# Turning the keys by quadrant products one step earlier, into the banks of x and v

### What is the reference?

```python
q, k, v = jnp.split(x @ qkv_w.T + qkv_b, 3, axis=-1)          # 8 heads of 16
q = (jax.nn.elu(q) + 1.0) / math.sqrt(E)
k = jax.nn.elu(k) + 1.0
...
log_lambda_cum = jnp.clip(jnp.cumsum(log_lambdas, axis=1), -50.0, 50.0)
k_decayed = k * jnp.exp(-log_lambda_cum)
q_decayed = q * jnp.exp(log_lambda_cum)
memory_state = jnp.cumsum(jnp.einsum('blhe,blhf->blhef', k_decayed, v), axis=1)
k_sum_decayed = jnp.cumsum(k_decayed, axis=1)
num = jnp.einsum('blhe,blhef->blhf', q_decayed, memory_state)
den = jnp.einsum('blhe,blhe->blh', q_decayed, k_sum_decayed)[..., None] + 1e-06
out = (num / den).reshape(Bsz, Lsz, D) @ out_w.T + out_b
```

### What does the change do?

k is turned by products with 64 x 64 quadrants of the identity, four to a tile, where one transpose of the whole tile did it. The turned halves (channels 0 to 63 and 64 to 127) go to the first 192 columns of two banks, those of x and v, which are now neighbours in one tensor. Group n = c + 1 is turned at the end of step c, between `inter(c)` and `turn(c - 1)`, and ScalarE copies it between two of the squares there. The turn waits for the clip, and the next `make_v` waits for the copy of the turned k in place of the clip.

```diff
-        bankX = ps("bankX", [P, 512])
-        bankVS = ps("bankVS", [P, 3, 512])
-        bankV = bankVS[:, 0, :]
-        bankS = bankVS[:, 1:3, :]
+        bankXVS = ps("bankXVS", [P, 4, 512])
+        bankX = bankXVS[:, 0, :]
+        bankV = bankXVS[:, 1, :]
+        bankS = bankXVS[:, 2:4, :]
...
+        kt_ps = bankXVS[:, 0:2, 0:TILES * C]
...
                 if g > 0:
                     pe.wait_ge(s_vc, g)
-                    pe.wait_ge(s_clip, g)
+                    pe.wait_ge(s_kt, g)
...
             def turn_k(g):
+
                 pe.wait_ge(s_k, g + 1)
+                pe.wait_ge(s_clip, g + 1)
                 for j in range(TILES):
-                    mm = pe.transpose(xqk_ps[:, P * j:P * j + P], k[g % GROUPS][:, P * j:P * j + P], cst_of["ident"])
+                    for half in (0, 1):
+                        for hh in (0, 1):
+                            ch = slice(C * hh, C * hh + C)
+                            x0 = P * j + C * half
+                            mm = pe.matmul(kt_ps[C * half:C * half + C, hh, C * j:C * j + C], k[g % GROUPS][ch, x0:x0 + C],
+                                           cst_of["ident"][ch, ch], start=True, stop=True, skip_group_check=True)
                 mm.then_inc(s_ktps, 1)
...
             for c in STEPS:
                 n, m, a, e = c + 1, c - 1, c + 2, c - 2
                 new, ahead = n < N_GROUPS, a < N_GROUPS
-                if c > 0:
-                    turn_k(c)
                 if new:
                     make_v(n)
                     make_q(n)
...
                 inter(c)
+                if new:
+                    turn_k(n)
                 if 0 <= m:
                     turn(m)
...
             def copy_ktok(g):
                 act.wait_ge(s_ktps, g + 1)
-                act.activation(ktok[g % GROUPS][:, :, :], xqk_ps.rearrange("p (t n) -> p t n", t=TILES),
-                               ACT.Copy).then_inc(s_kt, 1)
+                act.activation(ktok[g % GROUPS][:, :, :].rearrange("p t (b e) -> p b t e", b=2),
+                               kt_ps.rearrange("p b (t e) -> p b t e", t=TILES), ACT.Copy).then_inc(s_kt, 1)
...
-                if c > 0:
-                    copy_ktok(c)
                 if 0 <= e:
                     copy_turned(e)
...
                 if 0 <= e:
                     act.wait_ge(s_oc, e + 1)
-                    square(e, oc[e % GROUPS], (1, 2)).then_inc(s_osq, 1)
+                    square(e, oc[e % GROUPS], (1,))
+                if new:
+                    copy_ktok(n)
+                if 0 <= e:
+                    square(e, oc[e % GROUPS], (2,)).then_inc(s_osq, 1)
```

### Where does the old version spend its time?

The page is one execution under the profiler, slowest core; times in us unless marked ns, Lnnn a source line. Parts: engine busy times, 40 slices in busy tenths (PEclk is TensorE's granted clock), DMA queues, the critical chain, the costliest instruction groups (busy, mean ns, idle before and its releaser), DMA issues.

```text
span 246.6 us, 13782 instructions
## 1 busy us (share of the span) xinstructions
PE 224.0 (91%) x5750; PEld 170.2 (69%) x5750; DVE 185.4 (75%) x847; ACT 163.4 (66%) x474; POOL 165.6 (67%) x311
## 2 busy tenths in 40 slices
PE   3687899999999999999999999999999999998810
PEld 1344576787787878778787877878787787877710
DVE  1468766558888787977888788787878878686791
ACT  2343755777777777777777777777777767675742
POOL 7044330373977797797779779777977977754564
PEclk9999999999999999999999999999999999999975
DMA  5910221112133123313322221222133112111024
GB/s 138 292 25 23 64 66 58 40 45 66 36 77 90 53 76 78 93 42 85 82 69 65 71 74 61 77 80 77 53 85 83 54 49 56 53 47 41 16 55 96
DMA packets 26307, 17.20 MB, mean 70 GB/s; under 512 B 3459, under 2 KB 25603, under 8 KB 26245
## 3 DMA queue, kind: packets, MB, share of 16 engines
q1 hardware_dynamic: 25828, 16.12, 23.7%
q10 hardware_dynamic: 416, 0.20, 0.3%
HBM read 6.47 MB, written 4.72 MB: 45 GB/s over the span
## 4 chain that ended last, share of the span: by engine, by line
PE 86%; POOL 3%; DVE 2%; DMA 2%; issue 1%; ACT 1%; SPq 1%; POOLq 0%; DVEq 0%; ACTq 0%
PE bankVS L361 14%; PE bankN L417 13%; PE bankX L506 7%; PE bankX L513 7%; PE bankVS L472 6%; PE bankVS L496 6%; PE bankST L439 5%; PE bankX L537 5%; PE bankX L483 5%; PE bankN L402 4%; PE bankVS L454 4%; PE bankVS L366 3%; DMA wts<-in_weights 2%; PE bankVS L469 2%; POOL rn L1037 1%
## 5 line engine op out<-in xcount | busy, mean ns | idle before, releaser
L620 ACT ACTIVATE A<-bankVS 128x512 f32<-128x512 f32 x72 | 43.0, 597 | 28.4 <-PE bankVS L366 25.5
L1055 POOL TENSOR_TENSOR rn<-ve,minus_half 128x3 f32<-128x3 f32 x24 | 22.6, 942 | 48.3 <-DVE ve L806 48.3
L361 PE MATMUL bankVS<-qbd,k 64*64 64x256 f32 x576 | 45.4, 385 | 0.1
L417 PE MATMUL bankN<-vp,A 64*64 64x17 f32 x2304 | 41.1, 206 | 0.0
L417 PEld LDWEIGHTS bankN<-vp,A 64*64 64x64 f32 x2304 | 39.4, 135 | 2.0
L1060 POOL TENSOR_SCALAR xn<-h,rn 128x128 f32<-128x128 f32 x72 | 32.0, 457 | 2.5
L813 DVE TENSOR_TENSOR S<-bankST,cst 128x136 f32<-128x136 f32 x64 | 18.6, 291 | 19.6 <-PE bankST L439 19.6
L796 DVE BATCH_NORM_STATS2 stat<-h 128x6 f32<-128x128 f32 x144 | 32.1, 276 | 0.1
L1048 POOL TENSOR_SCALAR y<-h,sc,rn 128x128 f32<-128x128 f32 x59 | 29.7, 515 | 2.1
L1069 POOL TENSOR_TENSOR tt<-oc,scale 128x384 f32<-128x384 f32 x22 | 22.2, 1011 | 13.2 <-ACT oc L667 12.8
L1032 POOL TENSOR_TENSOR rr<-ms,minus_half 128x3 f32<-128x3 f32 x24 | 20.5, 853 | 6.7 <-DVE ms L852 6.7
(11 more groups left out here) (133 smaller groups left out, 512.0 us busy)
## 6 DMA issues: line engine op xcount, KB each, us to landing
qbd<-q SPq DMA_DIRECT2D x92, 48.0 KB, 2.3
result<-y SPq DMA_DIRECT2D x46, 96.0 KB, 2.3
h<-in_txt SPq DMA_DIRECT2D x32, 96.0 KB, 3.0
h<-in_txt SPq DMA_DIRECT2D x16, 64.0 KB, 2.8
pix<-in_patches SPq DMA_DIRECT2D x1, 512.0 KB, 6.9
h<-himg SPq DMA_DIRECT2D x7, 64.0 KB, 2.0
pix<-in_patches SPq DMA_DIRECT2D x1, 384.0 KB, 5.6
wts<-in_weights SPq DMA_DIRECT2D x1, 324.0 KB, 5.2
```

Source lines behind the costliest of these rows:

```text
L361: pe.matmul(sc_ps[C * half:C * half + C, hh, :], k[r][ch, x0:x0 + C], qbd[r][ch, :, x0:x0 + C], start=True, stop=False, skip_group_check=True)
L417: mm = pe.matmul(nd_ps[rows_of(half, hh), half, c0:c0 + W1E], A[j][tok, hh, h4, :], vp[r][tok, j, HB * hh + h4, :], start=False, stop=(j = ...
L620: act.activation(A[j][:, :, :, :].rearrange("p b h l -> p b (h l)"), sc_ps, ACT.Relu).then_inc(s_A, 1)
```

### How long did it take before?

| | before |
|---|---|
| time, median of 3 (lowest to highest) | 248.72 us (248.6 to 250.04) |
| profiled execution | 248.41 us, span 246.6 us |
| TensorE (PE) busy | 224.0 us, 91% of the span |
| VectorE (DVE) busy | 185.4 us, 75% |
| ScalarE (ACT) busy | 163.4 us, 66% |
| GpSimd (POOL) busy | 165.6 us, 67% |
| granted TensorE clock, mean | 0.981 |

### What happened to the run time?

New time over old: 1.0729, so slower.

| | before | after |
|---|---|---|
| time, median of 4 (lowest to highest) | 249.38 us (248.6 to 250.93) | 268.11 us (266.37 to 269.61) |
| ratio, 95% interval | | 1.0729 [1.0675, 1.0784] |
| profiled execution | 248.41 us, span 246.6 us | 269.61 us, span 267.7 us |
| TensorE busy | 224.0 us, 91% | 232.7 us, 87% |
| TensorE products in the records | 5750 | 6254 |

The change makes the kernel 7% slower, 18.7 us. The profiled execution of after was the slowest of its four, so the spans differ by 21.1 us.

A forecast was written before the change was run, and what follows sets the result against it. TensorE was taken to bound the kernel (86% of the chain of waits); +0.26 us a step over 22 steps, +5.8 us, less 0.5 us in the last step, gave 254.0 us, 250.5 to 257.5 in 8 cases of 10.

The forecast's parts named there:

- the copy of the turned k would no longer be hidden: Before v: v now waits for ScalarE's 0.49 us copy, with only the turn of the output (0.46 us) between.
- the direction: Whole kernel: slower, 254.0 us predicted; chance of slower by over 1% put at 0.77.
- The size of that term: v's wait for the copy: 0.19 us a step, within v starting at about 129.78 instead of 129.50, +0.28 us.
- the q product would give back 0.04 us: After v in each step: the q product makes up about 0.04 us of v's later start.
- The clip wait: Before the turn of k: it starts at 128.67, once the clip (to 128.62) is done; 0.02 us taken.
- quadrant products cost about the same as transposes: Turn of k on TensorE: twelve quadrant products 0.46 us against three whole-array turns 0.39 us, about 0.07 us a step more.
- the last step would gain 0.5 us: End of the run: the last step no longer sits waiting for its own copy, -0.5 us.
- The rival: Turn of k: copy starts sooner and is covered, whole-array switch saved, 247.5 us; faster by over 1% given 0.07.

### Why the time came out slower, and slower than predicted

The main cause of the 18.7 us is that half of the turned k was put into the bank of the v product. That makes v wait for ScalarE's copy of it, and with it came a wait of the turn for the clip (VectorE's limiting of the summed decay, which reads the same bank). With the turned k in banks that nobody reads at that time, and neither wait, the kernel took 251.1 us, 0.6% above the kernel before. Putting back v's wait alone gave 261.3 us, +10.2 us; putting back the clip wait alone gave 258.1 us, +7.0 us. The changed kernel took 268.1 us.

- **That the copy of the turned k would no longer be hidden, and the direction: right.** The prediction said that only the turn of the output would lie between the turn of k and the v product, and that this was too short. It is what the trace shows: 21 waits, 9.8 us in total.
- **The size of that term: wrong, 0.19 us a step taken, 0.51 us measured.** This is the step that failed first. The prediction counted 1.11 us from the start of the turn of k to the start of v, of which 0.92 us were covered by the two quadrant rows; it is 1.38 us (109.88 to 111.26). The modelled end of the turn and the start of the copy came 0.08 us later than taken. Above all, v started 0.25 us after the copy had ended, where 0.06 us was taken. That 0.06 us was read from the q product of the kernel before, which was not really held by the copy: it was queued behind the running v product and would have started then anyway. In the kernel without the waits q, which there waits for no copy, came 0.80 us after v, later than the 0.74 us of the kernel before. With the wait put last among v's waits 0.15 us were left, so 0.1 us of the 0.25 us was a further, already met wait behind the blocking one. And what covers the copy was overrated: without waits the two quadrant rows together take 0.81 us (102.87 to 103.68), not 0.92 us. This one boundary gives 0.57 us; over the three kinds of step, and to the next v product, it is 0.51 us.
- **That the q product would give back 0.04 us: wrong.** It came 0.77 us after v instead of 0.74 us. (The prediction's 0.26 us over 22 steps is 5.7 us, too, where it says 5.8.)
- **The clip wait: wrong by a factor of ten, 0.02 us taken, 0.23 us measured.** One boundary of the trace was read, where the clip ended 0.03 us before the turn would have started. The steps come in three kinds, and in the other two it ended 0.04 and 0.19 us after that moment. And the turn started 0.15 us after the clip's end (109.73 to 109.88), not 0.05 us.
- **That quadrant products cost about the same as transposes (0.07 us a step more): nearly right in their own time, wrong in what they bring along.** They hold TensorE for 0.35 us against 0.39 us, and without the waits the step was 0.08 us shorter, not longer. But the program has 504 more products on TensorE, each with a weight load, and 50 instruction packets of 16 KB where there were 46 (46 also with the three transposes moved to the new place). In every kernel with quadrant turns of k TensorE stopped several times with nothing to wait for: five stops in four steps of the kernel without the waits, which were 3.5 us longer together, and four stops of 0.8 to 1.0 us in the changed one. The kernel before with other products issued twice, and nothing else changed, stopped as well, 3.8 us in all. The stops go with the packets. In the changed kernel packets started at 136.48, 142.31, 152.43 and 249.64 us, and stops ended at 139.37, 145.11, 154.82 and 251.84 us, 2.9, 2.8, 2.4 and 2.2 us later; and all 31 stops of over 0.2 us in the eight traces end 2.2 to 3.0 us after the start of a packet, where packets are on average 4.2 to 4.6 us apart. (Left aside is the state product of the last group, which waits for other engines.) The prediction had no such term.
- **That the last step would gain 0.5 us: right, but in the changed kernel more than lost again.** In the kernel without the waits the part from the last v product to the end shrank from 30.72 to 30.24 us. In the changed kernel it grew to 32.93 us: a stop of 1.02 us falls into it, and then TensorE's clock is at its lower level while it still has work. The windows of the changed kernel, and under them that of the kernel before at the same distance from the last v product (start and end, length, busy of PE, PEld, DVE, ACT, POOL, then the granted clock, third from the end):

```profile
250.00:253.00 3.00, 1.98 (x64) 1.85 (x57) 0.80 (x3) 1.58 (x4) 1.94 (x4) 0.85 0.03 7
253.00:256.00 3.00, 2.32 (x31) 1.91 (x31) 2.10 (x10) 2.02 (x9) 0.00 (x0) 0.50 0.28 64
```

```profile
234.00:237.00 3.00, 1.00 (x7) 0.81 (x7) 2.77 (x14) 2.37 (x12) 0.88 (x1) 1.00 0.37 84
```

- **The rival, that saving a switch to the whole array would make it faster: half right.** The switches are real. With whole-array transposes at the new place the step was 8.85 us, with quadrants there and no waits 8.56 us, against 8.64 us before. But one boundary saves 0.08 us, and the two waits cost 0.23 and 0.51 us.

The step adds up: 8.64 - 0.08 (quadrants at the end of the step, no waits) + 0.23 (clip) + 0.51 (copy) = 9.30 us; the changed kernel's undisturbed step is 9.29 us. That is 0.65 us a step where 0.26 us was predicted, 8.6 us of the 13.4 us by which the measured loss (18.7 us) exceeds the predicted one (5.3 us); the rest is stops and the longer end. Over the 21 steps from the third v product to the last, the profiled pair differs by 16.1 us: 13.6 us by the step and 2.5 us by stops. The rest of the spans' difference is 2.2 us at the end and 2.8 us before the third v product, of which 1.05 us arose before the change acts at all: the first v product starts anywhere between 19.1 and 21.1 us in the eight traces.

Not settled: whether the stops are a supply of instructions that falls behind, and what sets when. The stops end at nearly the same distance behind a packet, and more products brought more stops in a kernel without other changes, but no run varied the supply itself. The rate alone does not explain it: undisturbed, the changed kernel gets through 27.9 products per us in the records and the kernel before through 27.5, yet only the changed kernel stops within its steps. Nor was it tried whether the turn has to wait for the clip at all: the clip reads columns 408 to 431 of the bank, and the turned k goes to columns 0 to 191. Nor was it separated why the remaining 0.15 us between the copy's end and v is more than the 0.06 us of a product that is queued behind another.

### What carries over to other kernels?

A PSUM bank is shared by all that touches it: before moving a result into the bank of another product, list who reads the bank and who writes it next, and count each as a wait of the densest engine. A wait on that engine must be covered by products worth the whole round (finish, wake the other engine, its work, wake back), and the wake is to be read where the engine stood idle, not where the product was queued. When TensorE issues very many small products, more of them can cost more than their own time, and the blocking wait of a product should be the last of its waits.

### What did the runs show of the hardware?

- TensorE stops for 0.2 to 1.5 us in the midst of products that wait for nothing, and more often once there are more of them: between the third v product and the last not once in the kernel before or in that with the place alone changed, but three to five times in every kernel with the quadrant turns of k or with doubled products. (Behind the last v product both of the former have one such stop too, of 0.45 and of 1.06 us.) Every such stop ends 2.2 to 3.0 us after the start of an instruction packet. The Trainium skill, "Runtime: NRT & Kernel Launch", section Instruction fetch mechanics, says that instructions come in 16 KiB blocks and that the cost of crossing from one to the next is mostly hidden. The 16 KB agree with the trace. If the stops are that cost, it was hidden in the kernel before but for 0.45 us, and with 9% more products it was not.
- A stop can cost more than its length. After one of 1.46 us the granted clock went from 1.00 to 0.50 (2.4 to 1.2 GHz) for some three microseconds, and that step took 12.19 instead of 8.8 us. It need not: after another stop of 1.46 us, in the kernel with the wait for the copy put last, the granted clock stayed at 1.00.
- Three whole-array transposes between two rows of quadrant products made the step 0.2 us longer (8.85 against 8.64 us) than the same transposes ahead of other whole-array products.
- A wait that is met already costs 0.1 us when it stands behind the one that blocks: v started 0.25 us after the copy with it, 0.15 us without it.
